# Cross-attention with keys and values taken as differences to the last key, scores waited for bank by bank, and probabilities turned two chunks to a bank

## The chip, the core and the metric

The kernel runs on one core of one Trainium2 chip. The metric is the device time of one execution in microseconds (us). The kernel before has a median of 1032.35 us over three runs (1031.74 to 1034.06).

Five engines work side by side, each through its own instructions in order: TensorE (PE, whose weight loads are listed as PEld), VectorE (DVE), ScalarE (ACT), GpSimd (POOL) and SyncE (SP), which issues the transfers. They meet only at semaphores: an instruction adds to one when it is done, and another engine waits until it has reached a count.

## The reference

The model keeps 64 batches of 32 tokens of width 128 and runs six layers over them: a cross-attention with 16 heads of width 8 over 257 context rows per batch, a self-attention, a soft mixture of experts, a second cross-attention over the same context, a comparison attention and a quantised feed-forward. The change is in the two cross-attentions alone:

```
q = split_heads(Q @ Wq.T + bq);  k = split_heads(K @ Wk.T + bk);  v = split_heads(V @ Wv.T + bv)
scores = einsum('bhqd,bhkd->bhqk', q, k) / sqrt(8)
attn = softmax(scores, axis=-1)
ctx = einsum('bhqk,bhkd->bhqd', attn, v)
return ctx @ Wo.T + bo
```

All data is f32. Q is the layer-normed token block, K and V are the context, 257 rows to a batch: 256 in two blocks of 128, and one more, the last key.

## The kernel before

**Tiles.** The tokens lie in 16 groups (`G`) of 128 rows, four batches (`BG`, index `b`) to a group. The 16 heads are four chunks (`NC`, index `c`) of four heads: with the four heads of a chunk side by side, q of a batch is a block of 128 columns (`q_bd`, built on POOL with a mask), and one matmul over 32 rows gives the scores of a chunk, 128 x 257, in PSUM bank `c` (0 to 3). Bank 4 (`KVB`) takes keys and values, banks 5 and 6 (`ONE` and `TWO`) take turned probabilities and small products, bank 7 (`OTB`) takes the outputs.

**One batch.** PE projects keys and values (`kv`, lines 267 to 277), DVE copies the values and adds their bias (`v_copy`), ACT copies the keys with their bias (`k_copy`). PE makes four score matmuls (`scores`, 279 to 288), once all four exponentials of the batch before are done (line 284). DVE takes the negated maximum of each chunk (`maxes`), ACT its exponential and row sum (`exps`). `turn(g, b, k)` transposes key block `k` of all four chunks, 4 x 128 x 128, into bank 5 for k = 0 and bank 6 for k = 1; DVE copies the first to SBUF and ACT the second (`pt_copy`). `pv` multiplies with the values, 32 output rows to a chunk.

**The last key.** Key 257 does not fit the two blocks. Its key vector comes from one matmul for all batches ahead of the groups (`kl_all`), and POOL puts it beside the others (line 633). Its values are projected with each group (line 263), get their bias on DVE (`vl_copy`) and are spread with `last_mask` on POOL (`last_blocks`, 652). Its probabilities are gathered on POOL (`last`, 638), turned on PE (`last_T`, 325), copied on ACT (462), and `last_values` (332) adds them to all four batches with four 128 x 128 matmuls.

**End of a group.** POOL spreads the reciprocal row sums (`rec_blocks`), PE turns them (`rec_T`), ACT copies them (`r_sb`), DVE multiplies (`scale_out`), POOL adds the four heads of a chunk position (`own_heads`), PE projects (`project_out`), DVE adds the residual (`update`).

**What sets the order.** The order on each engine is written out by hand in four functions `body(g, prev, cur, more)`, one for each engine, called by `over_groups` (lines 160 to 166): group 0, a loop over 1 to 14, group 15, and one call for what is left. A call works on group `g`, finishes `g - 1` and begins `g + 1`. Context comes in on SP's queue (`ctx_loads`, 1588), one transfer per batch, once the `kv` of the same batch of the group before has read the buffer.

## Time and profile before

| what | value |
|---|---|
| median of three runs | 1032.35 us |
| the profiled execution | 1032.15 us |
| its span, first to last instruction | 1030.3 us |
| PE / PEld busy | 900.1 / 600.1 us |
| DVE / ACT / POOL busy | 704.6 / 731.8 / 349.8 us |
| first cross-attention | about 13 to 260 us |
| second cross-attention | about 638 to 887 us |

The span is the stretch that the trace covers; 1.85 us of the profiled execution lie outside it. A busy time is the sum over an engine's instructions with overlap counted once; matmuls are pipelined and their ends are modelled, so what PE really issues is better read from the starts of its weight loads. In a loop round the trace repeats itself: 102.09 to 117.03 us is one group, 14.94 us, and the next one has the same length.

### The profile page before, as it was taken

The numbers are of one execution on the slowest core, as the hardware profiler recorded it, in microseconds if no ns is written. First come the engines' busy times: TensorE is split into PE (matmuls) and PEld (weight loads), VectorE is DVE, ScalarE is ACT, GpSimd is POOL, SyncE is SP. The second block draws the span as 40 slices with busy tenths as digits, with TensorE's granted clock in tenths as the row PEclk, the third lists the DMA queues.
The fourth block names the chain that finished last, engine by engine and source line by source line (L and its number), as shares of the span: only waits on it lengthen the run. The fifth ranks groups of instructions, "written<-read, shape, count | busy, mean of one in ns | idle before, by whom it ended". The sixth has DMA issues, their size and how long they took to land. (4 is left out here: it accounts for less than half of the span.)

```text
span 1030.3 us, 28625 instructions
## 1 busy us (share of the span) xinstructions
PE 900.1 (87%) x8424; PEld 600.1 (58%) x8426; DVE 704.6 (68%) x2031; ACT 731.8 (71%) x2053; POOL 349.8 (34%) x814
## 2 busy tenths in 40 slices
PE   6999999998788857999999997999999999793443
PEld 4777777776577732344443434777777777451111
DVE  4777777777588846555555442777777777586886
ACT  4888888886255525898888974888888888333555
POOL 3444535443567621110011001344544444331110
PEclk9999999999699967999999998999999999755555
DMA  6111111110000000000000000111111110000000
GB/s 217 37 36 36 31 37 34 36 36 22 1 1 0 0 1 1 1 1 1 2 1 1 2 1 17 33 35 36 36 36 36 33 34 15 1 1 0 1 20 21
DMA packets 23553, 22.84 MB, mean 22 GB/s; under 512 B 2240, under 2 KB 22848, under 8 KB 23376
## 3 DMA queue, kind: packets, MB, share of 16 engines
q1 hardware_dynamic: 23504, 22.22, 7.2%
q8 instruction: 26, 0.43, 0.2%
q14 instruction: 23, 0.19, 0.1%
HBM read 21.16 MB, written 1.05 MB: 22 GB/s over the span
## 5 line engine op out<-in xcount | busy, mean ns | idle before, releaser
L443 ACT ACTIVATE probs<-scores_ps,neg_max 128x257 f32<-128x257 f32 x512 | 237.7, 476 | 24.2 <-DVE neg_max L519 22.6
L519 DVE TENSOR_REDUCE neg_max<-scores_ps 128x1 f32<-128x257 f32 x512 | 183.4, 416 | 27.2 <-PE scores_ps L287 24.9
L223 POOL TENSOR_SCALAR veps<-mv 128x1 f32<-128x1 f32 x96 | 21.5, 224 | 369.3 <-DVE mv L217 369.1
L294 PE MATMUL bank<-cols_first,probs 128*128 128x128 f32 x1024 | 143.1, 277 | 1.3 <-DVE x_all L562 0.7
L1150 ACT ACTIVATE probs<-scores_ps 128x512 f32<-128x512 f32 x205 | 111.5, 616 | 23.2 <-PE scores_ps L1052 18.9
L294 PEld LDWEIGHTS bank<-cols_first,probs 128*128 128x128 f32 x1024 | 114.4, 141 | 19.7 <-issue 16.8
L443 ACT ACTIVATION_READ_ACCUMULATOR probs<-scores_ps,neg_max 128x1 f32 x512 | 104.8, 205 | 0.0
L287 PE MATMUL scores_ps<-kT,q_bd 32*128 32x257 f32 x1024 | 92.8, 432 | 5.2 <-ACT probs L443 5.2
L1052 PE MATMUL scores_ps<-xw,disp 32*128 32x512 f32 x410 | 85.3, 651 | 0.0
L652 POOL TENSOR_TENSOR vl_bd<-vl,last_mask 16x512 f32<-16x512 f32 x32 | 40.3, 1258 | 95.1 <-PE bank L332 95.1
L1061 PE MATMUL bank<-probs,combT 128*32 128x512 f32 x512 | 65.2, 602 | 0.6 <-ACT probs L1150 0.6
L630 POOL TENSOR_TENSOR q_bd<-qT,cols_first 128x128 f32<-128x128 f32 x128 | 51.5, 402 | 37.0 <-ACT qT L428 20.8
L531 DVE COPY pT<-bank 128x512 f32<-128x512 f32 x64 | 44.0, 688 | 25.9 <-PE bank L294 25.9
L450 ACT COPY pT<-bank 128x512 f32<-128x512 f32 x64 | 37.5, 586 | 30.5 <-PE bank L294 30.5
L1052 PE MATMUL bank<-xw,disp 32*128 32x512 f32 x102 | 57.5, 643 | 0.0
L225 POOL TENSOR_TENSOR rstd<-veps,pow_half 128x1 f32<-128x1 f32 x96 | 54.6, 569 | 8.0
L287 PEld LDWEIGHTS scores_ps<-kT,q_bd 32*128 32x128 f32 x1024 | 40.6, 185 | 28.0 <-issue 24.9
L531 DVE COPY pT_odd<-bank 128x512 f32<-128x512 f32 x64 | 43.9, 686 | 12.3 <-PE bank L294 12.2
L1465 PE MATMUL scores_ps<-identb,f_xq 128*128 128x128 bf16 x16 | 4.6, 287 | 49.3 <-DVE f_xq L1547 49.3
L644 POOL TENSOR_TENSOR rec_b<-row_rec,cols_first 128x512 f32<-128x512 f32 x32 | 33.6, 1049 | 30.6 <-DVE row_rec L526 30.5
L275 PEld LDWEIGHTS bank<-cols_last,ctxT 128*128 128x128 f32 x256 | 40.5, 199 | 3.8
L275 PEld LDWEIGHTS bank<-cols_first,ctxT 128*128 128x128 f32 x256 | 40.1, 198 | 3.7
(223 smaller groups left out, 2096.0 us busy)
## 6 DMA issues: line engine op xcount, KB each, us to landing
ctxT<-in_ctx_main SPq DMA_DIRECT2D x128, 128.0 KB, 2.0
cols_last<-in_cols_last SPq DMA_DIRECT2D x1, 1057.0 KB, 9.6
x_all<-in_x SPq DMA_DIRECT2D x1, 960.0 KB, 7.0
cols_moe<-in_cols_moe SPq DMA_DIRECT2D x1, 769.0 KB, 6.4
cols_self<-in_cols_self SPq DMA_DIRECT2D x1, 646.0 KB, 8.1
out_x<-x_all SPq DMA_DIRECT2D x1, 512.0 KB, 2.9
out_x<-x_all SPq DMA_DIRECT2D x1, 384.0 KB, 2.6
cols_first<-in_cols_first SPq DMA_DIRECT2D x1, 371.0 KB, 3.0
```

The source lines that it names most:

```text
L225: pool.tensor_tensor(rstd[:], veps[:], pow_half[:], ALU.pow).then_inc(s["ln_rstd"], 1)
L275: mm = pe.matmul(KVB[:, KM + k * D:KM + (k + 1) * D], ctxT[:, b, k * P:(k + 1) * P], W["wv"][:], start=True, stop=True)
L287: pe.matmul(bank[c][:, 0:KM + 1], q_bd[own, b].rearrange("p h q -> p (h q)"), kT[own, b, :], start=True, stop=True).then_inc(s["s_mm"], 1)
L294: mm = pe.transpose(PTB[k][:, c * P:(c + 1) * P], probs[:, b, c, k * P:(k + 1) * P], ident[:])
L443: nc.scalar.activation(probs[:, b, c, :], bank[c][:, 0:KM + 1], ACT.Exp, bias=neg_max[:, b, c:c + 1], scale=1.0, accum_out=row_sum[:, b, c ...
L519: dve.tensor_reduce(neg_max[:, b, c:c + 1], bank[c][:, 0:KM + 1], AX.X, ALU.max, negate=True).then_inc(s["mx_sb"], 1)
L531: dve.tensor_copy(probsT[b % 2][:, 0].rearrange("p c q -> p (c q)"), ONE[:, :]).then_inc(s["pt0_sb"], 1)
L630: pool.tensor_tensor(q_bd[:, b], qT[:, b * S:(b + 1) * S].unsqueeze(1).broadcast_to([P, HC, S]), head_mask[:].unsqueeze(2).broadcast_to([P ...
L652: pool.tensor_tensor(vl_bd[0:BG * NC], vl[:].unsqueeze(1).broadcast_to([BG * NC, BG, D]), last_mask[:].rearrange("p (b d) -> p b d", b=BG) ...
L1052: pe.matmul(RING[n % len(RING)][:, :], disp[own, g % 2, k * P:(k + 1) * P], xw[own, g % 2], start=True, stop=True).then_inc(s["m_h_mm"], 1)
L1061: mm = pe.matmul(bank[7][32 * b:32 * b + 32, :], combT[:, g % 2, k, 32 * b:32 * b + 32], h_act[:, k % 2, b], start=(k == 0), stop=(k == NK ...
L1150: nc.scalar.activation(h_act[:, k % 2, b], RING[n % len(RING)][:, :], ACT.Gelu).then_inc(s["m_h"], 1)
```

## The change

**Differences.** POOL subtracts the last context row from each of the 256 others, in the buffer where they landed (`difference`, one 128 x 256 instruction per batch), and `kv` waits for that in place of the transfer. Scores then differ from the old ones by the same amount in each column, which the softmax takes out; the last key's difference is zero, so that its column of `kT` holds the key bias alone, written once per layer. The last key's value, with the value bias, is projected for all batches ahead of the groups (`vl_all`) and added at the end of `own_heads`, with one more POOL instruction (`oP`). `last`, `last_T`, `last_values`, `last_blocks`, `vl_input`, `vl_copy`, the per-batch copy of the key column and the transfer of `last_mask` are gone. `v_copy` is a plain copy.

**Waits.** `scores` waits for the exponential of its own chunk of the batch before, ahead of each of the four matmuls. `turn(g, b, k)` turns both key blocks of chunks 2k and 2k + 1 and waits for these two chunks' exponentials.

**Order.** All four bodies are written anew; the statistics of the layer norm run two groups ahead (`far`), and the loop covers groups 1 to 13, with group 14 outside.

PE, from the start of a loop round before (the names are tiles: `probs` the exponentials, `bank` a PSUM bank, `pT` and `pT_odd` the turned probabilities of even and odd batches, `rec_b` the reciprocals):

```order
L287 MATMUL scores_ps<-kT,q_bd 128x257 x4
L347 REGISTER_ALU
L292 ISA
L294 MATMUL bank<-cols_first,probs 128x128 x8
L269 ISA
L271 REGISTER_ALU
L273 MATMUL bank<-ctxT,cols_first 128x256
L275 MATMUL bank<-cols_first,ctxT 128x128 x2
L318 MATMUL bank<-cols_first,rec_b 128x128 x4
L307 MATMUL bank<-pT,v_key 32x128 x8
L299 REGISTER_ALU
L307 MATMUL bank<-pT_odd,v_key 32x128 x8
```

and after, the same stretch with the waits:

```order
L282 ISA [waits qbd,kT_sb]
L283 MATMUL scores_ps<-kT,q_bd 128x257 [waits exp_sb]
L282 REGISTER_ALU
L283 MATMUL scores_ps<-kT,q_bd 128x257 [waits exp_sb]
L282 REGISTER_ALU
L283 MATMUL scores_ps<-kT,q_bd 128x257 [waits exp_sb]
L282 REGISTER_ALU
L283 MATMUL scores_ps<-kT,q_bd 128x257 [waits exp_sb]
L297 ISA
L305 MATMUL bank<-pT,v_key 32x128 [waits v_sb,pt1_sb,pt0_sb]
L305 MATMUL bank<-pT,v_key 32x128 x7
L288 ISA [waits pt0_sb]
```

The four score matmuls have a register instruction and a wait of their own between them, and the value matmuls of batch 2 follow them at once, where the transposes of batch 3 stood.

PE, the middle of a round before, where the last key is worked on (`p_last` its probabilities, `vl_bd` its spread values):

```order
L325 MATMUL bank<-cols_first,p_last 16x128
L292 REGISTER_ALU
L294 MATMUL bank<-cols_first,probs 128x128 x4
L271 REGISTER_ALU
L273 MATMUL bank<-ctxT,cols_first 128x256
L275 MATMUL bank<-cols_first,ctxT 128x128 x2
L332 MATMUL bank<-plT,vl_bd 128x128 x4
```

and after:

```order
L268 MATMUL bank<-ctxT,cols_first 128x256
L270 MATMUL bank<-cols_first,ctxT 128x128 x2
...
L291 MATMUL bank<-cols_first,probs 128x128 x8
...
L305 MATMUL bank<-pT_odd,v_key 32x128 x8
...
L254 MATMUL bank<-cols_first,xn 128x128
```

The five last-key matmuls are gone from here, and the value matmuls of batch 3 have moved down behind both turns of batch 0.

POOL, a loop round before, down to the first of four pairs of `q_bd` and `kT`:

```order
L638 COPY p_last<-probs 128x16
L644 TENSOR_TENSOR rec_b<-row_rec,cols_first 128x512
...
L622 COPY vl_in<-cols_first 128x16
...
L223 TENSOR_SCALAR veps<-mv 128x1
L225 TENSOR_TENSOR rstd<-veps,pow_half 128x1
L652 TENSOR_TENSOR vl_bd<-vl,last_mask 16x512
...
L242 TENSOR_TENSOR xb<-x_all,row_first 128x128
L661 TENSOR_TENSOR oH<-oT 128x256
L664 TENSOR_TENSOR oS<-oH 128x128
...
L630 TENSOR_TENSOR q_bd<-qT,cols_first 128x128
...
L633 COPY kT<-kl_all 128x1
```

and after, the round from its start (two differences stand where the first is shown) down to the residual's `xb`:

```order
L595 TENSOR_TENSOR rec_b<-row_rec,cols_first 128x512 [waits rt_mm]
L605 TENSOR_TENSOR oH<-oT 128x256 [waits ot_sb,om_sb]
L607 TENSOR_TENSOR oP<-oH 128x128 [waits oh_sb]
...
L610 TENSOR_TENSOR oS<-oP,vl_all 128x128
...
L578 TENSOR_TENSOR ctxT<-ctxT,cols_first 128x256
...
L587 TENSOR_TENSOR q_bd<-qT,cols_first 128x128 [waits s_mm]
...
L220 TENSOR_SCALAR veps<-mv 128x1 [waits ln_mv,x_loaded]
L222 TENSOR_TENSOR rstd<-veps,pow_half 128x1 [waits ln_veps]
...
L239 TENSOR_TENSOR xb<-x_all,row_first 128x128
```

`oH` now stands straight behind `rec_b`, so that all that follows it in the round (four differences, four `q_bd`, the layer norm's two) waits for the scaled output `oT` first.

The diff, with most removed lines left out (they are in the listing above):

```diff
-                pe.wait_ge(s["vlin"], n + 1)
-                pe.matmul(ONE[0:BG * NC, P:P + D], vl_in[:].rearrange("p b c -> p (b c)"), W["wv"][:],
-                          start=True, stop=True)
+                if not (isinstance(g, int) and g == 0):
+                    pe.wait_ge(s["pt0_sb"], BG * (G * l + g - 1) + 2)
                 pe.matmul(ONE[:, 0:P], W["wq"][:], xnT[:], start=True, stop=True).then_inc(s["q_mm"], 1)
 
             def kv(g, b):
                 n = BG * (G * l + g) + b
-                pe.wait_ge(ctx_ld[b], 16 * (G * l + g + 1))
+                pe.wait_ge(ctx_df[b], G * l + g + 1)
                 if not (isinstance(g, int) and g == 0 and b == 0):
                     pe.wait_ge(s["kT_sb"], n)
...
-                pe.wait_ge(s["exp_sb"], NC * n)
                 for c in range(NC):
                     own = slice(32 * c, 32 * c + 32)
+                    if not (isinstance(g, int) and g == 0 and b == 0 and l == 0):
+                        pe.wait_ge(s["exp_sb"], NC * (n - 1) + c + 1)
                     pe.matmul(bank[c][:, 0:KM + 1], q_bd[own, b].rearrange("p h q -> p (h q)"), kT[own, b, :],
                               start=True, stop=True).then_inc(s["s_mm"], 1)
 
             def turn(g, b, k):
                 n = BG * (G * l + g) + b
-                pe.wait_ge(s["exp_sb"], NC * n + NC)
-                for c in range(NC):
-                    mm = pe.transpose(PTB[k][:, c * P:(c + 1) * P], probs[:, b, c, k * P:(k + 1) * P], ident[:])
+                pe.wait_ge(s["exp_sb"], NC * n + 2 * k + 2)
+                for c in (2 * k, 2 * k + 1):
+                    for kb in range(KB):
+                        mm = pe.transpose(PTB[k][:, (c % 2 * KB + kb) * P:(c % 2 * KB + kb + 1) * P],
+                                          probs[:, b, c, kb * P:(kb + 1) * P], ident[:])
                 mm.then_inc(s["t0_mm" if k == 0 else "t1_mm"], 1)
 
...
+            def body(g, prev, cur, more, far):
 
                 n = BG * (G * l + g)
                 if cur:
                     scores(g, 0)
                 if prev:
+                    pv(g - 1, 2)
                     pe.wait_ge(s["pt0_sb"], n - 1)
                     turn(g - 1, 3, 0)
...
                 if cur:
                     kv(g, 2)
                 if prev:
+                    pe.wait_ge(s["pt1_sb"], n - 1)
+                    turn(g - 1, 3, 1)
                     rec_T(g - 1)
...
                 if cur:
                     scores(g, 1)
...
+                    kv(g, 3)
                     pe.wait_ge(s["r_sb"], G * l + g)
                     turn(g, 0, 0)
...
+                    pe.wait_ge(s["pt1_sb"], n)
+                    turn(g, 0, 1)
                 if prev:
...
+                    pv(g - 1, 3)
                 if more:
                     norm_T(g + 1)
                 if cur:
+                    scores(g, 2)
+                    pe.wait_ge(s["pt1_sb"], n + 1)
+                    turn(g, 1, 1)
+                    pe.wait_ge(s["pt0_sb"], n + 1)
+                    if more:
+                        pe.wait_ge(s["ln_xnT"], TURNS[ph] + g + 2)
+                    turn(g, 1, 0)
                     pv(g, 0)
                 if more:
+                    kv(g + 1, 0)
                     q_proj(g + 1)
...
                 if cur:
...
                     scores(g, 3)
                 if prev:
                     pe.wait_ge(s["pt1_sb"], n + (2 if cur else 0))
                     project_out(g - 1)
+                if cur:
+                    if more:
+                        pe.wait_ge(s["qT_sb"], G * l + g + 2)
+                    else:
+                        pe.wait_ge(s["pt0_sb"], n + 2)
+                    turn(g, 2, 0)
                 if more:
                     kv(g + 1, 1)
                 if cur:
...
                     pe.wait_ge(s["x_upd"], G * ph + g)
                     pe.wait_ge(s["pt1_sb"], n + 2)
                     turn(g, 2, 1)
+                    pv(g, 1)
 
             if l == 0:
                 pe.wait_ge(s["w_loaded"], 16 * NW_FIRST)
             else:
                 pe.wait_ge(s["x_upd"], G * ph)
...
+            pe.matmul(KVB[:, 0:NB], W["wv"][:], ctx_last[:], start=True, stop=True).then_inc(s["vl_mm"], 1)
...
 
             def exps(g, b, chunks=range(NC)):
                 n = BG * (G * l + g) + b
-                act.wait_ge(s["plast"], G * l + g)
                 for c in chunks:
                     act.wait_ge(s["mx_sb"], NC * n + c + 1)
...
+            def body(g, prev, cur, more, far):
                 if cur:
...
+                    exps(g, 0)
+                    k_copy(g, 2)
                 if prev:
                     rec_T(g - 1)
...
+                    pt_copy(g - 1, 3)
                 if cur:
                     exps(g, 1)
                     pt_copy(g, 0)
...
                 if more:
                     norm_T(g + 1)
                 if cur:
...
+                    k_copy(g, 3)
+                    exps(g, 2)
+                    pt_copy(g, 1)
                 if more:
                     q_copy(g + 1)
...
                     k_copy(g + 1, 0)
                 if cur:
...
             def pt_copy(g, b):
                 n = BG * (G * l + g) + b
                 dve.wait_ge(s["t0_mm"], n + 1)
...
+                dve.tensor_copy(probsT[b % 2][:, 0:NC // 2].rearrange("p c k q -> p (c k q)"), ONE[:, :]).then_inc(s["pt0_sb"], 1)
 
             def v_copy(g, b):
                 n = BG * (G * l + g) + b
...
+                dve.tensor_copy(v_key[:, b].rearrange("p k d -> p (k d)"), KVB[:, KM:KM + KB * D]).then_inc(s["v_sb"], 1)
+
+            def scale_out(g):
+
                 n = G * l + g
...
+                dve.wait_ge(s["pv_mm"], BG * (n + 1))
                 dve.wait_ge(s["r_sb"], n + 1)
                 dve.wait_ge(s["oh_sb"], n)
...
+            def body(g, prev, cur, more, far):
                 spare = l == 0 and cur and not more
+                first = not prev
                 if prev:
                     recip(g - 1)
                 if cur:
...
+                    maxes(g, 0)
+                if first:
+                    ln_stats(dve, ph, 1)
                 if prev:
                     pt_copy(g - 1, 3)
...
                 if spare:
                     slot_squares(dve)
                 if cur:
                     v_copy(g, 2)
                     maxes(g, 1)
+                    pt_copy(g, 0)
                     v_copy(g, 3)
...
+                if first:
+                    ln_apply(dve, ph, 1)
                 if prev:
                     scale_out(g - 1)
                 if cur:
                     maxes(g, 2)
...
                     pt_copy(g, 1)
                 if spare:
                     weight_sums(dve)
+                if far:
+                    ln_stats(dve, ph, g + 2)
+                if more:
+                    v_copy(g + 1, 0)
                 if cur:
...
+                    maxes(g, 3, (0, 1))
                 if prev:
                     update(g - 1)
                 if cur:
+                    maxes(g, 3, (2, 3))
                     pt_copy(g, 2)
+                if far:
+                    ln_apply(dve, ph, g + 2)
                 if more:
                     v_copy(g + 1, 1)
...
         def xattn_pool(pool, l):
             ph = 3 * l
 
...
+            def difference(g, b):
+
                 n = G * l + g
...
+                pool.wait_ge(ctx_ld[b], 16 * (n + 1))
+                pool.tensor_tensor(ctxT[:, b, :], ctxT[:, b, :],
+                                   ctx_last[:, bass.ds(BG * g + b, 1)].broadcast_to([P, KM]), ALU.subtract).then_inc(ctx_df[b], 1)
 
             def q_blocks(g, b, first=False):
 
                     pool.wait_ge(s["s_mm"], NC * (BG * (n - 1) + b + 1))
                 pool.tensor_tensor(q_bd[:, b],
                                    qT[:, b * S:(b + 1) * S].unsqueeze(1).broadcast_to([P, HC, S]),
...
+                                   head_mask[:].unsqueeze(2).broadcast_to([P, HC, S]), ALU.mult).then_inc(s["qbd"], 1)
 
             def own_heads(g):
 
                 n = G * l + g
                 pool.wait_ge(s["ot_sb"], n)
                 pool.tensor_tensor(oH[:], scaled[:, :, 0:HC // 2], scaled[:, :, HC // 2:HC], ALU.add).then_inc(s["oh_sb"], 1)
                 pool.wait_ge(s["oh_sb"], n + 1)
+                pool.tensor_tensor(oP[:], oH[:, :, 0], oH[:, :, 1], ALU.add).then_inc(s["op_sb"], 1)
+                pool.wait_ge(s["op_sb"], n + 1)
                 pool.wait_ge(s["out_mm"], n)
...
+                pool.tensor_tensor(oS[:], oP[:], vl_all[:, bass.ds(BG * g, BG)].unsqueeze(2).broadcast_to([P, BG, S]),
+                                   ALU.add).then_inc(s["ot_sb"], 1)
+
+            def body(g, prev, cur, more, far):
                 if prev:
...
                     rec_blocks(g - 1)
+                    own_heads(g - 1)
+                else:
+                    ln_pow(pool, ph, 1)
                 if more:
...
+                    difference(g + 1, 1)
+                    difference(g + 1, 2)
+                    q_blocks(g + 1, 0)
+                if far:
+                    ln_pow(pool, ph, g + 2)
                 if cur:
...
+                    add_bias(pool, ph, g, r_x[l]["bo"])
+                if far:
+                    difference(g + 2, 0)
+                if more:
+                    q_blocks(g + 1, 1)
+                    q_blocks(g + 1, 2)
+                    difference(g + 1, 3)
+                    q_blocks(g + 1, 3)
                 if l == 0 and cur and not more:
                     slot_rms(pool)
...
 
             if l == 0:
                 pool.memset(pow_half[:], -0.5).then_inc(s["pow_ready"], 1)
...
+                pool.wait_ge(s["pow_ready"], 1)
             ln_pow(pool, ph, 0)
             pool.wait_ge(s["w_loaded"], 16 * NW_FIRST)
...
+            if l:
+                pool.wait_ge(s["s_mm"], NC * BG * G)
+            for b in range(BG):
+                bk = pool.tensor_copy(kT[:, b, KM:KM + 1], b_x[l]["bk"][:])
+            bk.then_inc(s["bk_sb"], 1)
+            difference(0, 0)
+            difference(0, 1)
             for b in range(BG):
                 q_blocks(0, b, first=l == 0)
+            difference(0, 2)
+            difference(0, 3)
+            difference(1, 0)
             over_groups(pool, body)
 ```

## Rows read from the trace of the kernel before

**Rows 1.** The page: busy time of the engines, and the clock in 40 slices.

```profile
PE 900.1 (87%) x8424; PEld 600.1 (58%) x8426; DVE 704.6 (68%) x2031; ACT 731.8 (71%) x2053; POOL 349.8 (34%) x814
...
PEclk9999999999699967999999998999999999755555
```

**Rows 2.** Windows: stretch, its length, busy time of each engine, clock, DMA share, GB/s.

```profile
102.09:117.03 14.94, 14.94 (x173) 11.76 (x173) 11.56 (x32) 12.81 (x44) 7.03 (x17) 1.00 0.12 35
117.03:131.97 14.94, 14.94 (x173) 11.76 (x173) 11.56 (x32) 12.81 (x44) 7.03 (x17) 1.00 0.14 38
```

**Rows 3.** Waits, 60 to 240 us: engine, line, releaser: total us, times, longest us.

```profile
PEld scores_ps L287 <- issue: 8.4, 48, 0.2
...
PEld bank L339 <- ACT pT_odd L450: 4.0, 12, 0.3
...
ACT pT L450 <- PE bank L294: 12.0, 24, 0.5
```

**Rows 4.** Timeline of PE's weight loads in one round: start, us, operation, idle before.

```profile
102.09 0.31 PEld L287 LDWEIGHTS scores_ps<-kT,q_bd 32*128 32x128 f32 x8 [0.17 <-issue]
102.73 0.86 PEld L294 LDWEIGHTS bank<-cols_first,probs 128*128 128x128 f32 x8 [0.33 <-issue]
...
105.08 0.38 PEld L307 LDWEIGHTS bank<-pT,v_key 128*32 128x32 f32 x16 [0.17 <-issue]
105.43 0.46 PEld L307 LDWEIGHTS bank<-pT_odd,v_key 128*32 128x32 f32 x16
106.09 0.31 PEld L287 LDWEIGHTS scores_ps<-kT,q_bd 32*128 32x128 f32 x8 [0.20 <-issue]
...
106.74 0.47 PEld L294 LDWEIGHTS bank<-cols_first,probs 128*128 128x128 f32 x4
107.18 0.30 PEld L273 LDWEIGHTS bank<-ctxT,cols_first 128*128 128x128 f32 x2
...
108.06 0.97 PEld L332 LDWEIGHTS bank<-plT,vl_bd 128*128 128x128 f32 x8
108.95 0.47 PEld L294 LDWEIGHTS bank<-cols_first,probs 128*128 128x128 f32 x4
...
110.99 0.11 PEld L263 LDWEIGHTS bank<-cols_first,vl_in 128*16 128x16 f32 x2
111.31 0.30 PEld L265 LDWEIGHTS bank<-xnT,cols_first 128*128 128x128 f32 x2 [0.21 <-issue]
```

**Rows 5.** PE's queue, line 284, over the whole run: ns min/median/max.

```profile
L284 PEldq ALU_OP  x112: 36/36/42, 26.4 to 861.2; - x112
```

**Rows 6.** Timeline: scores to maximum to exponential, and the last exponential to scores.

```profile
106.82 1.42 DVE L519 TENSOR_REDUCE neg_max<-scores_ps 128x1 f32<-128x257 f32 x4 [0.61 <-PE scores_ps L287]
...
107.28 0.48 ACT L443 ACTIVATE probs<-scores_ps,neg_max 128x257 f32<-128x257 f32 x1
...
246.67 0.48 ACT L443 ACTIVATE probs<-scores_ps,neg_max 128x257 f32<-128x257 f32 x1
...
247.38 0.72 PE L287 MATMUL scores_ps<-kT,q_bd 32*128 32x257 f32 x8 [0.87 <-ACT probs L443]
```

**Rows 7.** POOL's groups in 102.09:117.03: busy us, mean ns of one, idle before.

```profile
L652 POOL TENSOR_TENSOR vl_bd<-vl,last_mask 16x512 f32<-16x512 f32 x1 | 1.3, 1260 | 3.0 <-PE bank L332 3.0
L644 POOL TENSOR_TENSOR rec_b<-row_rec,cols_first 128x512 f32<-128x512 f32 x1 | 1.1, 1050 | 1.0 <-DVE row_rec L526 1.0
L633 POOL COPY kT<-kl_all 128x1 f32 x4 | 0.7, 186 | 0.0
L661 POOL TENSOR_TENSOR oH<-oT 128x256 f32<-128x256 f32 x1 | 0.7, 717 | 0.0
...
L664 POOL TENSOR_TENSOR oS<-oH 128x128 f32<-128x128 f32 x1 | 0.5, 457 | 0.1
```

**Rows 8.** Transfers, and what the first matmul of PE waits for.

```profile
ctxT<-in_ctx_main SPq DMA_DIRECT2D x128, 128.0 KB, 2.0
...
5.56 0.50 PEld L405 LDWEIGHTS bank<-cols_first 128*128 128x128 f32 x2 [5.56 <-DMA last_mask<-in_last_mask]
```

192 lines of the change are left out of this document (32 added, 160 removed).

## The prediction

> **What bounds the kernel now.** I read the page first. PE is busy 87% of the span, ACT 71%, DVE 68%, POOL 34% [rows 1], and the clock digits stand at 9 in both cross-attentions but for their beginnings and ends, so the rounds in question run at 2.4 GHz. An average over six layers says little, so I looked at the windows of one loop round next. Two rounds in a row read alike: 14.94 us, with PE busy for all of it, ACT for 12.81, DVE for 11.56 and POOL for 7.03 [rows 2]. A modelled PE busy time can hide a wait, so the third view was the waits. Between 60 and 240 us PE's weight loads sat idle for "issue", in pieces of 0.2 us: 48 times ahead of the scores. The one wait put down to another engine is 0.3 us ahead of the output projection, 12 times [rows 3], and the same 0.33 us stands behind every block of scores whatever comes next. ACT and DVE are the ones that wait for PE, as in the 12.0 us of `pT` [rows 3]. The fourth view, the weight loads in order of time, confirms it [rows 4]: one block starts as the last ends. **PE's own queue is the bound, round after round**, and a round costs what PE issues.
>
> **Units of that queue**, each from one start to the next [rows 4]: a block of four score matmuls 102.09 to 102.73, 0.64 us; four transposes 106.74 to 107.18, 0.44; a `kv` 107.18 to 108.06, 0.88; a block of value matmuls 0.35, from 105.08 to 105.43. Where the array passes to 32-row or 32-column pieces there is a gap of 0.17 to 0.20 us [rows 4], and the space to the next block is about 0.13 more behind `pv`.
>
> **Part by part, for one round.**
>
> *Last key off PE.* `last_values` takes 108.06 to 108.95, 0.89 us. The projection of the last values takes 110.99 to 111.31, 0.32 us. `last_T` starts with the turn behind it (0.01 us). All lie in the queue that bounds. Together -1.22 us.
>
> *One more change of shape.* Before, `pv` of batches 2 and 3 stand together, three entries into 32 columns in all; after, all four stand apart. One more entry at 0.17 to 0.20, and one more exit; but batch 2 comes straight behind the scores, where 0.33 us of drain is in the 0.64 already. Bounds 0 and 0.35; I take 0.24, nearest to one entry and part of an exit.
>
> *Waits chunk by chunk.* Twelve register instructions more per round in PE's queue, 36 ns each [rows 5]: 0 if they are carried out while earlier matmuls stream, 0.43 if none is. In rows 4 the gap ahead of a block of scores is 0.17 to 0.20 whatever number of register instructions stands ahead of it, so the queue reads ahead. I take 0.05.
>
> So a round becomes 14.94 - 1.22 + 0.24 + 0.05 = 14.01 us, if nobody makes PE wait.
>
> **Does anybody?** I laid the new order out on these units with the first score matmul at 0. Scores of batch 1 come at 3.55, of 2 at 6.98, of 3 at 10.5, `pv` of batch 3 at 6.14, the next round at 14.0. From scores to their first maximum is 0.73 us, to the first exponential 0.46 more (106.09 to 106.82 to 107.28), and the four follow at 0.46 each; from the start of the fourth exponential to the scores that wait for it 0.71 (246.67 to 247.38) [rows 4, 6]. Exponentials of batch 0 thus start at 1.19 and allow the last chunk of batch 1 at 3.3, 0.3 ahead of PE. For batches 2 and 3 and the next batch 0, whose exponentials start at 4.8, 8.2 and 11.7, the room is about 0.15, 0.25 and 0.15 us. It is small, but what is late then is one chunk's matmul and not four. ACT loses `last_T`'s copy and would be occupied 12.6 of 14.0 us, DVE loses `vl_copy`, 11.3 of 14.0. `v_copy` without its bias I cost at no difference: it is still one pass over 256 columns from PSUM.
>
> *POOL.* It gains four differences. The nearest row is `oH`, the same 128 x 256 elements from SBUF, 0.72 us [rows 7]; the dearest that could be meant is `vl_bd` with 1.26 us for 512 elements. It gains `oP`, like `oS` 0.46 us, and loses `vl_bd` 1.26, four columns of `kT` 0.74, and 0.40 of two small copies. Sum: 7.03 + 2.88 + 0.46 - 2.40 = 8.0 us of 14.0. But its queue is now tied up: `own_heads` stands first behind `rec_b`, so everything else of the round starts once `oT` is there, at about 7.5 on my layout. From there `oH` to `rec_b` is 8.7 us of instructions and some 0.3 of waits for `qT`; `rec_b` ends at 16.5, that is 2.5 in the next round, and PE wants it at 2.9. Room 0.4 us, so cost nothing, held as a rival. The transfer that the first difference waits for is issued behind `kv` at 9.2 and takes 2.0 us to land [rows 8], about 12.5, while POOL reaches it at 12.8.
>
> **The sum.** 28 loop rounds x 0.93 = 26.0 us. Group 15 of each layer, the same PE work without register instructions: 2 x 0.9 = 1.8. Group 0 has no `last_values` and is held up by the latency of its own chain; it loses the 0.32: 2 x 0.3 = 0.6. Starts: PE waits for `last_mask` until 5.56 us [rows 8], with a smaller transfer left as the last: 0.5, bounds 0 and 1, and 0.3 ahead of the second layer's first `kv`. Behind the last group PE has `last_T`, its copy and `last_values` off the chain, but `pv` of batch 3 now follows a copy that ACT makes behind `r_sb`, and `oP` adds 0.5: I take 0. Everything behind the cross-attentions is the same work. In all 29.2 us. The profiled execution took 1032.15 us, of which 1.85 lie outside its span, unchanged: 1032.15 - 29.2 = 1003.0. The median shown is 0.2 above that execution, so 1003.2; I say **1003**.
>
> **Rivals.**
>
> *A. The four heads of a block come apart.* They are fast because they stream side by side. For it: a register instruction now stands between each two, and the room to the exponentials is 0.15 us. Against it: the queue reads ahead. A lone pass of 257 columns costs twice one of 128, 0.22 us (a quarter of 0.44, doubled), so eight in a row 1.74 instead of 0.64. If a quarter of that is lost, 0.27 x 4 = 1.1 a round, the round is 15.1: 28 x 0.16 lost, less 2.7 gained at the ends, 1034. Wholly apart, 4.4 a round, about 1130. TensorE: Matmul & The Clock Gate of the Trainium skill, in "Measured speedup vs the span model", gives 3.07x for four row tiles of 512 columns; by that figure the price wholly apart would be 0.64 x 2.07 x 4 = 5.3 a round. The trace's 1.74 / 0.64 = 2.7 says nearly as much, and it is a rule against this edit.
>
> *B. DVE and POOL get in each other's way.* POOL now works during the normalisation `xn`, which reads and writes SBUF, and with 1 us more. If `xn` waits for a difference (0.72 us), DVE's next maxima come up to 0.4 late, which the rooms of 0.15 to 0.3 don't cover: 0.1 to 0.3 us a round, 3 to 8 us, 1006 to 1011; twice a round, 1016. SBUF — State Buffer of the Trainium skill, section "SBUF: two separate sides", says that the port pair which the two share is locked for a whole instruction and the other blocks. No row of before shows a lengthened `xn`; no run here shows it yet.
>
> *C. POOL's chain becomes the bound: the slower case.* For it: the chain closes on itself, `oT`, `own_heads`, differences, `q_bd`, `rec_b`, turn, copy, `oT`: 9.0 us on POOL and 4.6 from `rec_b`'s turn to `oT` make 13.6. Against it: the `oH` row. If a difference costs 1.26 us, as the `vl_bd` row has, the cycle is 13.6 + 4 x 0.54 = 15.8, 0.8 over the old round: 28 x 0.8 less 2.7 = +20, 1052. It decides the sign above 1.1 us a difference (13.6 + 4 x 0.36 = 15.0).
>
> *D. All is hidden.* No price for the change of shape and for the registers: a round of 13.7, 8 us more, 994.
>
> **How the numbers follow.** Forecast 0.62, with its own range 997 to 1009; D 0.05; B 0.15; A in part 0.08, wholly 0.02; C 0.08. What a measurement of this kernel can tell from no change is 0.2%, 2.1 us. A in part covers 1020 to 1040: a third of it faster, a third the same, a third slower. Faster: 0.62 + 0.05 + 0.15 + 0.03 = 0.85, and 0.03 for a mixture of B and C that stays below; same 0.03; slower 0.09. The range 992 to 1019 holds forecast, D and B and leaves A and C out.
>
> **What will show it.** In the new profile: a loop round near 14.0 us between two first score blocks, and still no wait of PE's weight loads for another engine above 0.1 us in sum per round. `scores_ps` blocks of 0.64 us (A: 0.8 and more). The difference at 0.7 us (C: 1.1). `xn` at 0.34 us and the first maximum 0.73 behind the scores (B: late). `rec_b` done before PE wants its turn. The prediction is wrong if PE waits for ACT at the fourth chunk, if the round ends on POOL, or if the shape changes cost more than the 0.35 at most that I gave them.

## The result, and the profile after

The changed kernel takes 1020.5 us (median of 4 runs, 1017.24 to 1025.08); the kernel before took 1033.0 beside it (4 runs). The ratio is 0.9883, with a 95% interval of 0.9842 to 0.9923. It is faster, as forecast, but 1003 was forecast and the range ended at 1019. The profiled execution took 1017.24 us, its span is 1015.4. It is the fastest of the four (granted clock 0.903 against 0.892 to 0.895 in the others), so the stretches below add up to 14.9 us where the medians give 12.5.

The page of the changed kernel, busy times and clock, for [rows 1]:

```profile
PE 882.4 (87%) x8074; PEld 580.2 (57%) x8074; DVE 706.9 (70%) x1999; ACT 721.4 (71%) x2021; POOL 368.4 (36%) x756
...
PEclk9999999999699977999999998999999999655555
```

PE has lost some 350 matmuls and 18 us of busy time. The clock in both cross-attentions is what it was.

Two loop rounds and the round of group 14 as windows (stretch, length, busy of PE, PEld, DVE, ACT, POOL, clock, DMA share, GB/s), for [rows 2]:

```profile
101.35:115.94 14.59, 14.52 (x161) 11.21 (x161) 11.69 (x30) 12.50 (x44) 7.55 (x16) 1.00 0.13 36
115.94:130.53 14.59, 14.52 (x161) 11.21 (x161) 11.70 (x30) 12.51 (x44) 7.54 (x16) 1.00 0.12 36
217.96:231.89 13.93, 13.93 (x165) 10.69 (x161) 10.75 (x28) 12.42 (x44) 7.00 (x14) 1.00 0.13 40
```

This is the most telling view. A loop round lasts 14.59 us where 14.01 was forecast. But the changed loop ends at group 13, and group 14 is written out behind it: the same matmuls for PE in the same order, with constant counts in the waits. That round lasts 13.93, and the forecast without its register term is 13.96. So the matmuls alone don't cost the missing 0.66 us; the experiments below ask what in the loop does.

Where is it? PE's weight loads in order of time over the same round, for [rows 4]:

```profile
101.35 0.64 PEld L283 LDWEIGHTS scores_ps<-kT,q_bd 32*128 32x128 f32 x8 [0.33 <-ACT probs L422]
102.32 0.38 PEld L305 LDWEIGHTS bank<-pT,v_key 128*32 128x32 f32 x16 [0.33 <-issue]
102.89 0.42 PEld L291 LDWEIGHTS bank<-cols_first,probs 128*128 128x128 f32 x4 [0.20 <-issue]
...
105.23 0.31 PEld L283 LDWEIGHTS scores_ps<-kT,q_bd 32*128 32x128 f32 x8 [0.17 <-issue]
105.88 0.30 PEld L268 LDWEIGHTS bank<-ctxT,cols_first 128*128 128x128 f32 x2 [0.33 <-ACT kT L415]
...
108.40 0.14 PEld L254 LDWEIGHTS bank<-cols_first,xn 128*128 128x128 f32 x1 [0.20 <-issue]
108.66 0.52 PEld L283 LDWEIGHTS scores_ps<-kT,q_bd 32*128 32x128 f32 x8
109.51 0.86 PEld L291 LDWEIGHTS bank<-cols_first,probs 128*128 128x128 f32 x8 [0.33 <-issue]
...
112.41 0.31 PEld L283 LDWEIGHTS scores_ps<-kT,q_bd 32*128 32x128 f32 x8
113.06 0.30 PEld L322 LDWEIGHTS bank<-cols_first,oS 128*128 128x128 f32 x2 [0.33 <-issue]
```

Before, each block of four score matmuls had its eight weight loads inside 0.31 us and took 0.64 to the next block. Batches 1 and 3 still do: 105.23 to 105.88, 112.41 to 113.06. Batch 0 has its loads spread over 0.64 and takes 101.35 to 102.32, 0.97. Batch 2 has 0.52 and takes 108.66 to 109.51, 0.85. The gap ahead of batch 0 is 0.33 instead of 0.17 to 0.20. So 0.32 + 0.21 + 0.13 = 0.66 us, which is the whole of it.

The row puts the gap down to `probs`, that is to an exponential. ACT's last two instructions of batch 3 ahead of it say otherwise (start, length):

```profile
100.38 0.48 ACT L422 ACTIVATE probs<-scores_ps,neg_max 128x257 f32<-128x257 f32 x1
100.74 0.21 ACT L422 ACTIVATION_READ_ACCUMULATOR probs<-scores_ps,neg_max 128x1 f32 x1
```

They end at 100.95, 0.4 us before the first score matmul: the named releaser had long been done. What does stand between the matmuls is seen in the instructions of PE's queue on line 282, the wait inside the loop over the four chunks of heads (ns min/median/max, first and last start, over the whole run):

```profile
L282 PEldq ALU_OP  x312: 32/32/42, 28.0 to 832.8; - x156
L282 PEldq FUSED_REGOPS  x104: 37/40/57, 27.8 to 832.5; - x104
```

That is three ALU_OP and one FUSED_REGOPS for each of the 104 blocks in the loops (4 x 13 x 2), each of some 35 ns. They calculate the counts to wait for. When do they run? The same line in three short windows, around the blocks of batch 0, of batch 1 and of batch 2:

```profile
L282 PEldq ALU_OP  x3: 32/32/36, 101.4 to 101.6; - x3
...
L282 PEldq ALU_OP  x3: 32/32/32, 104.7 to 104.9; - x3
...
L282 PEldq ALU_OP  x3: 32/32/32, 108.6 to 108.8; - x3
```

Ahead of batch 1, whose first load is at 105.23, the queue has carried out all of them by 104.9: it is ahead of the matmuls, and the block stays whole. For batch 0 they run from 101.4 to 101.6, behind the first load at 101.35, and for batch 2 from 108.6 to 108.8, around the first load at 108.66. They start 0.1 us apart although each lasts 32 ns, and so do the four matmuls, which the prediction calls the four heads of a block.

Other expectations of the prediction read as follows, in rows of waits (60 to 220 us), of the round's POOL groups (busy, mean ns) and of the tile `xn`, the layer-normed tokens:

```profile
POOL oH L605 <- DVE oT L510: 68.7, 11, 6.3
...
L578 POOL TENSOR_TENSOR ctxT<-ctxT,cols_first 128x256 f32<-128x256 f32 x4 | 2.4, 612 | 0.0
...
L230 DVE TENSOR_SCALAR xn<-x_all,mv,rstd x9: 544/547/549, 71.5 to 188.2; 128x128 f32 x9
```

The difference costs 0.61 us (0.72 taken). `xn` takes 0.55 instead of 0.34, but is off PE's path in the loop. `own_heads` waits 6.3 us for `oT`; the layout had 5.0 (2.5 to 7.5).

The span by stretches, each end read as the start of a first score block or of the last `x_all` update of a layer (before, after, difference in us):

| stretch | before | after | gained | forecast |
|---|---|---|---|---|
| start to first scores | 13.02 | 12.08 | 0.94 | 0.5 |
| group 0, both layers | 14.38 + 16.52 | 15.99 + 14.91 | 0.0 | 0.6 |
| groups 1 to 14, first layer | 209.15 | 203.81 | 5.3 | 13.0 |
| groups 1 to 14, second layer | 210.17 | 204.13 | 6.0 | 13.0 |
| group 15 and tail, both layers | 23.19 + 21.69 | 23.76 + 21.82 | -0.7 | 1.8 |
| last update of layer one to second layer's scores | 378.69 | 375.57 | 3.1 | 0.3 |
| last update to the end | 143.49 | 143.35 | 0.1 | 0 |

The sum is 14.9. The rounds brought 11.4 instead of 26.0, and that is the error. The 3.1 us between the cross-attentions I don't count for the change, but for the 0.3 that was forecast there and can't be told apart. It is the self-attention and the experts, with the same work, and it takes 380.90 us at a granted clock of 0.92 in one of the experiments below (e3) and 376.79 at 0.93 in another (e8), though both have the same instructions there.

### The profile page after: what moved, and what is told of

It reads as the page before. It is cut to its first block and busy times, and to the rows that moved or that the text cites. A ratio compares the mean times of both kernels' runs of the same rounds, so it can differ in the third digit from the quotient of the medians.

```text
span 1015.4 us, 27640 instructions
## 1 busy us (share of the span) xinstructions
PE 882.4 (87%) x8074; PEld 580.2 (57%) x8074; DVE 706.9 (70%) x1999; ACT 721.4 (71%) x2021; POOL 368.4 (36%) x756
## 5 line engine op out<-in xcount | busy, mean ns | idle before, releaser
L422 ACT ACTIVATE probs<-scores_ps,neg_max 128x257 f32<-128x257 f32 x512 | 236.1, 474 | 28.4 <-DVE neg_max L483 28.1
L291 PE MATMUL bank<-cols_first,probs 128*128 128x128 f32 x1024 | 147.6, 276 | 0.8 <-DVE x_all L517 0.8
L291 PEld LDWEIGHTS bank<-cols_first,probs 128*128 128x128 f32 x1024 | 115.7, 141 | 19.1 <-issue 16.5
L283 PE MATMUL scores_ps<-kT,q_bd 32*128 32x257 f32 x1024 | 111.4, 432 | 2.0
L422 ACT ACTIVATION_READ_ACCUMULATOR probs<-scores_ps,neg_max 128x1 f32 x512 | 104.2, 203 | 0.0
L605 POOL TENSOR_TENSOR oH<-oT 128x256 f32<-128x256 f32 x32 | 23.2, 725 | 194.2 <-DVE oT L510 194.2
L502 DVE COPY v_key<-bank 128x256 f32<-128x256 f32 x128 | 54.3, 425 | 48.4 <-PE bank L270 30.8
L578 POOL TENSOR_TENSOR ctxT<-ctxT,cols_first 128x256 f32<-128x256 f32 x128 | 77.0, 612 | 10.4 <-DMA ctxT<-in_ctx_main 10.4
L283 PEld LDWEIGHTS scores_ps<-kT,q_bd 32*128 32x128 f32 x1024 | 58.1, 185 | 24.7 <-ACT probs L422 9.7
L415 ACT ACTIVATE kT<-bank,cols_first 128x256 f32<-128x256 f32 x64 | 30.4, 474 | 20.8 <-DVE v_key L502 20.4
L268 PE MATMUL bank<-ctxT,cols_first 128*128 128x256 f32 x128 | 43.0, 419 | 1.8 <-ACT kT L415 1.8
## 6 DMA issues: line engine op xcount, KB each, us to landing
ctxT<-in_ctx_main SPq DMA_DIRECT2D x128, 128.0 KB, 2.0
```

The source lines that it names most:

```text
L283: pe.matmul(bank[c][:, 0:KM + 1], q_bd[own, b].rearrange("p h q -> p (h q)"), kT[own, b, :], start=True, stop=True).then_inc(s["s_mm"], 1)
L291: mm = pe.transpose(PTB[k][:, (c % 2 * KB + kb) * P:(c % 2 * KB + kb + 1) * P], probs[:, b, c, kb * P:(kb + 1) * P], ident[:])
L422: nc.scalar.activation(probs[:, b, c, :], bank[c][:, 0:KM + 1], ACT.Exp, bias=neg_max[:, b, c:c + 1], scale=1.0, accum_out=row_sum[:, b, c ...
L502: dve.tensor_copy(v_key[:, b].rearrange("p k d -> p (k d)"), KVB[:, KM:KM + KB * D]).then_inc(s["v_sb"], 1)
L578: pool.tensor_tensor(ctxT[:, b, :], ctxT[:, b, :], ctx_last[:, bass.ds(BG * g + b, 1)].broadcast_to([P, KM]), ALU.subtract).then_inc(ctx_d ...
```

## Experiments

Every ratio is to the kernel before, run beside; that of the changed kernel is 0.9883. e1, e3, e5, e6, e8 and e9 are edits of the changed kernel, e2, e4, e7 and e10 of the kernel before.

Theory R, after the first look: the register instructions between the four score matmuls pull them apart where PE's queue holds nothing else. Its rivals: the exponentials are late (E), POOL or its shared way to SBUF holds something up (P), or a round in this order can't be shorter (O).

### e1, e9: the waits or the register instructions

e1 gives the changed kernel one wait for each block again:

```diff
+                pe.wait_ge(s["exp_sb"], NC * n)
                 for c in range(NC):
...
-                    if not (isinstance(g, int) and g == 0 and b == 0 and l == 0):
-                        pe.wait_ge(s["exp_sb"], NC * (n - 1) + c + 1)
```

> The changed kernel with one wait for the four exponentials ahead of each block of scores, as before the change, and all else as changed. Theory R (the three register instructions between the four score matmuls, carried out where PE's queue holds nothing, pull the heads apart at the first and third block of a round): the blocks at 0.97 and 0.85 us fall to about 0.65, the loop round from 14.59 to 14.05-14.15 us, the time by 12 to 15 us to about 1005. Rival E (the blocks are long because exponentials come late, which waiting chunk by chunk softens): the round becomes longer than 14.6 us, the time 1020 or more.

Measured: 1007.46 us, ratio 0.9777 (0.9745 to 0.981). A round lasts 14.06. Rows of one, batches 0, 1 and 2:

```profile
100.15 0.32 PEld L282 LDWEIGHTS scores_ps<-kT,q_bd 32*128 32x128 f32 x8 [0.32 <-ACT probs L421]
100.80 0.38 PEld L304 LDWEIGHTS bank<-pT,v_key 128*32 128x32 f32 x16 [0.33 <-issue]
...
103.72 0.31 PEld L282 LDWEIGHTS scores_ps<-kT,q_bd 32*128 32x128 f32 x8 [0.17 <-issue]
...
107.15 0.31 PEld L282 LDWEIGHTS scores_ps<-kT,q_bd 32*128 32x128 f32 x8
107.80 0.86 PEld L290 LDWEIGHTS bank<-cols_first,probs 128*128 128x128 f32 x8 [0.33 <-issue]
```

All blocks are back at 0.65. The block's own wait for the last exponential costs nothing, so the finer wait had nothing to gain here.

e9 keeps the four waits, all for the same count, so that nothing is calculated between them:

```diff
-                        pe.wait_ge(s["exp_sb"], NC * (n - 1) + c + 1)
+                        pe.wait_ge(s["exp_sb"], NC * n)
```

> The changed kernel where each of the four score matmuls waits, but all four for the same count (all exponentials of the batch before), so that the three waits stay and the three register instructions between them go. Theory R (the register instructions are the price): as with one wait for the block, blocks at 0.65 us, round 14.06 us, 1005 to 1009 us. Rival W (a wait of its own on a matmul is the price): first and third block stay at 0.97 and 0.85 us, round 14.6 us, 1017 to 1021 us.

Measured: 1007.79 us, ratio 0.977 (0.9729 to 0.981), round 14.06. The row of the same line for it:

```profile
L282 PEldq ALU_OP  x104: 36/36/42, 27.9 to 822.4; - x104
```

One register instruction to a block in place of four. Four waits without them cost what one wait costs: the price of 0.53 us lies in the register instructions. E falls with both runs.

### e2: the same waits in the kernel before

```diff
-                pe.wait_ge(s["exp_sb"], NC * n)
                 for c in range(NC):
                     own = slice(32 * c, 32 * c + 32)
+                    if not (isinstance(g, int) and g == 0 and b == 0 and l == 0):
+                        pe.wait_ge(s["exp_sb"], NC * (n - 1) + c + 1)
```

> The kernel before with the wait chunk by chunk ahead of each score matmul, and nothing else changed. Theory R: the blocks behind which PE's queue is full (after value matmuls, after transposes) stay at 0.64 us, the one at the loop's head grows by about 0.3, so the round goes from 14.94 to 15.2-15.3 us and the time up by 8 to 12 us. Rival E: scores start earlier, no block is longer, the round is the same or shorter, 1025 to 1033 us.

Measured: 1031.34 us, ratio 0.999 (0.9975 to 1.0005), round 14.94. A miss for theory R as it stood. Its queue instructions, and batch 0 of a round:

```profile
L287 PEldq ALU_OP  x336: 32/32/42, 26.2 to 861.2; - x168
L287 PEldq FUSED_REGOPS  x112: 37/37/57, 26.0 to 860.8; - x112
...
101.71 0.31 PEld L288 LDWEIGHTS scores_ps<-kT,q_bd 32*128 32x128 f32 x8 [0.17 <-issue]
102.35 0.85 PEld L295 LDWEIGHTS bank<-cols_first,probs 128*128 128x128 f32 x8 [0.33 <-issue]
```

Three and one to a block, 112 blocks, as in the changed kernel, and no block longer than 0.66. So the instructions alone aren't the price; what stands ahead of them matters. In the order of before, eight transposes (0.86 us) stand ahead of batch 0, and the queue reads through the branch and the four register instructions in that time. The window of this block shows it: the last of them starts at 101.6, and the loads at 101.71.

```profile
L287 PEldq ALU_OP  x3: 32/32/36, 101.3 to 101.6; - x3
```

In the changed order it is `pv` of batch 1, 0.38 us of small matmuls, and ahead of batch 2 `pv` of batch 3 and a lone transpose.

### e3, e8: no registers at all

e3 writes PE's rounds of the changed kernel out, e8 those of PE, ACT, DVE and POOL:

```diff
+        def over_groups_unrolled(body):
+            for g in range(G + 1):
+                body(g, g > 0, g < G, g < G - 1, g < G - 2)
...
-            over_groups(pe, body)
+            over_groups_unrolled(body)
```

> The changed kernel with PE's 17 calls of the group body written out one after the other (no loop, all counts constant, no register instruction on PE); the other engines keep their loops. Theory R: every round is 13.9 to 14.0 us, as the one of group 14 already is in the changed kernel (13.93), so 26 rounds lose 0.66 us each, 17 us, to 1001-1005 us. Rival (group 14 is short because the other engines run without loops or without work for a further group there): the rounds stay at 14.4-14.6 us, 1015-1020 us. If fetching the longer program costs PE something, single rounds are longer at irregular places.

> The changed kernel with the group bodies of all four engines written out, no loop and no register instruction on any. Theory R: PE's round is 13.93 us, as with PE alone written out, with single longer rounds where an engine waits for its program to be fetched (PE alone: 14.1 to 14.3 in some rounds); 1001 to 1007 us. Rival: the loops of ACT, DVE and POOL held PE up as well, rounds below 13.9 us and below 1000 us; or fetching four long programs costs more than the loops, over 1010 us.

Measured: e3 1006.03 us, ratio 0.976 (0.9727 to 0.9793); e8 1004.04, ratio 0.9737 (0.9699 to 0.9774). A window of e8, and one row of e3:

```profile
97.64:111.57 13.93, 13.93 (x165) 10.68 (x162) 11.35 (x30) 12.42 (x44) 7.57 (x16) 1.00 0.14 39
```

```profile
114.80 0.42 PEld L321 LDWEIGHTS bank<-cols_first,rec_b 128*128 128x128 f32 x4 [0.38 <-POOL rec_b L600]
```

With constants in the waits PE does this order in 13.93 us, nearly round after round: O falls, and so do E and P as a bound of 14.59. The 0.13 us between e1 and e8 is the gap ahead of batch 0, 0.32 in the loop and 0.20 written out (0.20 in e3 as well). At that place the loop has its branch in PE's queue, here over the whole run of the changed kernel, and register instructions around it; the two weren't taken out one by one.

```profile
L159 PEldq COMPARE_BRANCH  x26: 83/215/233, 42.2 to 835.9; - x26
```

e3 ends 1 us above the 1001 to 1005 that were expected. Some of its rounds last 14.1 to 14.3, and there PE waits for `rec_b`. Some 3 us ahead of one such wait, at 114.80, POOL had waited 1.00 us for a transfer of context, and all that follows it there came late, `rec_b` too:

```profile
111.46 0.61 POOL L583 TENSOR_TENSOR ctxT<-ctxT,cols_first 128x256 f32<-128x256 f32 x1 [1.00 <-DMA ctxT<-in_ctx_main]
```

Between 60 and 220 us both waits occur four times. In e8 POOL waits so twice, 0.7 us at most, and the wait for `rec_b` is gone from PE's rows. What made those transfers late isn't shown. e8 has the lowest median here, 16.5 us under the changed kernel (15 by the ratios), at the price of a longer program; but the intervals of e8, e3, e1 and e9 overlap, so it's the rounds that show what the loop costs, and not the medians.

### e4: the same done to the kernel before

> The kernel before with PE's rounds written out instead of looped, no other change. Theory R (register instructions cost PE time only where its queue has nothing read ahead, which rounds of before have nowhere but at their 0.33 us gaps ahead of the scores): a round stays at 14.94, at most the 15.01 of the second layer falls to 14.94; in all 1028 to 1033. Rival (every loop round of PE pays for its branch and registers, before as after): rounds shorten by 0.3 us or more, in all below 1023; then most of what the unrolled after gained is not owed to the change at all.

Measured: 1031.36 us, ratio 0.9982 (0.9958 to 1.0006). PE's rounds written out as in e3:

```profile
102.15:117.09 14.94, 14.94 (x173) 11.76 (x172) 11.56 (x32) 12.83 (x44) 7.04 (x17) 1.00 0.11 34
```

14.94 as in the loop; in the second layer 15.01 fell to 14.94. The looping costs the old order next to nothing, 0.07 us a round of the second layer. What e3 and e8 gained was a price that came with the change.

### e5: which blocks pay

The lone transpose goes behind the scores of batch 2:

```diff
+                if cur:
+                    scores(g, 2)
                 if more:
                     norm_T(g + 1)
                 if cur:
-                    scores(g, 2)
```

> The changed kernel with the transpose of the normalised tokens behind the third block of scores in place of ahead of it, so that this block follows the sixteen weight loads of the value matmuls. Theory R: PE's queue is then full when the block's register instructions come, the block falls from 0.85 to about 0.65 us, the round from 14.59 to about 14.4, the time by 4 to 6 us. Rival (the excess belongs to that block's place in the dependencies, not to what stands ahead of it): the block stays at 0.85 us or the round at 14.6 us.

Measured: 1015.68 us, ratio 0.985 (0.9817 to 0.9884); a round lasts 14.54. Rows of batches 2 and 3:

```profile
107.90 0.32 PEld L283 LDWEIGHTS scores_ps<-kT,q_bd 32*128 32x128 f32 x8 [0.20 <-ACT probs L423]
108.55 0.14 PEld L254 LDWEIGHTS bank<-cols_first,xn 128*128 128x128 f32 x1 [0.33 <-issue]
108.61 0.47 PEld L291 LDWEIGHTS bank<-cols_first,probs 128*128 128x128 f32 x4
109.33 0.42 PEld L291 LDWEIGHTS bank<-cols_first,probs 128*128 128x128 f32 x4 [0.24 <-issue]
...
111.79 0.38 PEld L283 LDWEIGHTS scores_ps<-kT,q_bd 32*128 32x128 f32 x8
112.50 0.30 PEld L322 LDWEIGHTS bank<-cols_first,oS 128*128 128x128 f32 x2 [0.33 <-issue]
```

Batch 2 is back at 0.65, as expected, but batch 3 has risen to 0.71 and a gap of 0.24 has come between two transposes. Of the 0.21 only 0.05 is gained; the round was expected at 14.4. So the 4.8 us by the medians, though inside the expected 4 to 6, aren't owed to the rounds (26 x 0.05 = 1.3). The gap has its own cause: with the transpose, ACT's copy of it came later too, and the second turn of batch 1 waits for that copy:

```profile
108.99 0.27 ACT L403 COPY xnT<-bank 128x128 f32<-128x128 f32 x1 [0.66 <-PE bank L254]
```

It ends at 109.26, the next load is at 109.33. That what stands ahead of a block decides is shown, and it isn't length alone: batch 0 with 0.97 and batch 2 with 0.65 both stand behind one `pv` of 0.38 here. The queue's time tells them apart. Ahead of batch 2 there is no branch, and the register instructions are through just in time:

```profile
L282 PEldq ALU_OP  x3: 32/32/32, 107.6 to 107.8; - x3
```

The loads come at 107.90. For batch 3 the last of them starts at 111.8, with the first load at 111.79, and that block is the one of 0.71.

### e6: POOL's part

The difference is taken of 1 column of 256 only, so the keys and values of the other 255 are not made relative to the last one.

```diff
-                pool.tensor_tensor(ctxT[:, b, :], ctxT[:, b, :],
-                                   ctx_last[:, bass.ds(BG * g + b, 1)].broadcast_to([P, KM]), ALU.subtract).then_inc(ctx_df[b], 1)
+                pool.tensor_tensor(ctxT[:, b, 0:1], ctxT[:, b, 0:1],
+                                   ctx_last[:, bass.ds(BG * g + b, 1)], ALU.subtract).then_inc(ctx_df[b], 1)
```

> The changed kernel with the difference taken in one column of 256 only, so that the other keys and values are not shifted (part of the computation is left out); POOL's four instructions fall from 0.61 to about 0.2 us each. Theory R: POOL has room, PE's queue is the bound, round 14.59 us and 1017 to 1021 us as changed. Rival B and C of the prediction (POOL's work holds DVE up, or its chain is the bound): the round falls below 14.5 us, 1015 us or less; the normalisation on DVE goes from 0.55 back to 0.34 us in any case if it is POOL that lengthens it.

Measured: 1020.59 us, ratio 0.9895 (0.9852 to 0.9938), the loop round 14.59 as in the changed kernel. The instruction fell from 612 ns to

```profile
L578 POOL TENSOR_TENSOR ctxT<-ctxT,cols_first x38: 188/192/195, 68.2 to 199.7; 128x1 f32<-128x1 f32 x38
```

POOL has 1.7 us less to do in a round, and the round doesn't move. P falls, and with it rivals B and C of the prediction as far as the differences go. For the rest of POOL's work e8 speaks, where POOL is busy 7.57 us of rounds of 13.93.

### e7, e10: the last key's matmuls, alone

e7 is the kernel before with one of the four matmuls of `last_values`: the last key's values reach one batch in four.

```diff
-                for b in range(BG):
+                for b in range(BG - 1, BG):
```

> The kernel before with one of the four matmuls that add the last key's values (three of four batches miss that part). Theory R (PE's queue is the bound of a round and each matmul taken out comes back in full): the round falls by three quarters of 0.89, from 14.94 to 14.27 us, the time by about 20 to 1010-1014 us. Rival (another engine's chain is close behind and takes over): less than half of that, 1022 us or more.

Measured: 1054.0 us, ratio 1.0225 (1.0185 to 1.0264). **Less work, and 2% slower**, where the rival had only a smaller gain: a round takes 15.75 us, although PE has 0.66 less to do. DVE, POOL and PE in one round:

```profile
112.83 1.34 DVE L233 TENSOR_SCALAR xn<-x_all,mv,rstd 128x128 f32 x1
...
112.82 1.26 POOL L652 TENSOR_TENSOR vl_bd<-vl,last_mask 16x512 f32<-16x512 f32 x1 [2.35 <-PE bank L332]
...
113.39 0.31 PEld L287 LDWEIGHTS scores_ps<-kT,q_bd 32*128 32x128 f32 x8 [0.52 <-ACT probs L443]
114.88 0.14 PEld L257 LDWEIGHTS bank<-cols_first,xn 128*128 128x128 f32 x1 [1.18 <-DVE xn L233]
```

`vl_bd` may start once `last_values` has read the tile. Three matmuls fewer, and it starts 0.01 us ahead of `xn`. `xn` then takes 1.34 us instead of the 0.34 it takes before, which is `vl_bd`'s 1.26 and a little, and PE's transpose of `xn` waits 1.18 us. SBUF — State Buffer of the Trainium skill, section "SBUF: two separate sides", says that a GpSimd instruction which starts first keeps the port pair it shares with VectorE for its whole length. The trace agrees in that `xn` ends only behind `vl_bd`, at 114.17 against 114.08; but the 0.09 us between the two ends is less than `xn`'s own 0.34, so the rows don't show it blocked from its start to that point.

e10 takes that out: the same kernel, and `vl_bd` waits until `xn` is done.

```diff
+                if more:
+                    pool.wait_ge(s["ln_xn"], G * ph + g + 2)
                 if cur:
                     last_blocks(g)
```

> The kernel before with one of the four last_values matmuls (part of the values is left out, as in the run e7_before_one_last), and POOL's vl_bd now waits until xn of the next group is done. Theory L (the slow rounds of that run came from vl_bd lying over xn on DVE and POOL's shared way to SBUF; PE's queue is the bound otherwise): xn is back at about 0.34 us, PE's three missing matmuls show in full, a round is 14.94 - 0.66 = 14.28 us, in all 1012 to 1015. Rival (the shorter queue of PE itself is not worth its time, because some other engine bounds the round, or the lateness of xn has another cause): xn stays above 1 us or the round stays above 14.8, in all over 1028.

Measured: 1022.23 us, ratio 0.9885 (0.9851 to 0.992): between the two theories. A round takes 14.75.

```profile
L233 DVE TENSOR_SCALAR xn<-x_all,mv,rstd x5: 336/337/339, 63.7 to 122.7; 128x128 f32 x5
...
108.49 0.31 PEld L287 LDWEIGHTS scores_ps<-kT,q_bd 32*128 32x128 f32 x8 [0.52 <-ACT probs L443]
109.14 0.14 PEld L257 LDWEIGHTS bank<-cols_first,xn 128*128 128x128 f32 x1 [0.33 <-issue]
109.58 0.41 PEld L307 LDWEIGHTS bank<-pT,v_key 128*32 128x32 f32 x16 [0.31 <-issue]
```

`xn` is back at 0.34: that the overlap made it long is shown. But only 0.19 of the 0.66 us came home. PE has 0.66 us less ahead of the scores of batch 2 now, and 0.35 of it goes into a wait for the exponentials of batch 1 (0.52 in the row, against 0.17 before); here the named releaser is the true one, ACT's last instruction ends 0.05 us ahead. And `pv` comes 0.44 behind the transpose instead of 0.27. In the old order the last key's matmuls were cover for ACT; taken out by themselves, three quarters of them bring back less than a third of their time. In the changed order the last key is gone, and group 14 lasts 13.93; that it takes the new order for this is my reading, no run has the last key off PE in the old one.

## Why the prediction missed, point by point

- **PE's queue is the bound.** Right, before and after: PE is busy 14.52 of 14.59 and 13.93 of 13.93.
- **Last key off PE, -1.22, and one more change of shape, +0.24.** Right in sum: 13.96 forecast for the matmuls, 13.93 measured in group 14 and in all of e8's steady rounds. The two terms were not measured apart.
- **Waits chunk by chunk, +0.05, bounds 0 and 0.43.** This step failed. The loop pays 0.66 us for register instructions and its branch: 0.53 between the four matmuls of a block (e1 and e9 take it away) and 0.13 in the gap ahead of batch 0 (e8 does). Two errors stand in it. "The queue reads ahead" was read from gaps in the old order, where the queue has eight or four transposes or the two `pv` of batches 2 and 3 to get ahead in, and then used for an order that puts a single `pv` behind the loop's branch, or a single `pv` and a lone transpose, there. And the upper bound counted the instructions' own 36 ns. What counts is the time that each takes in the queue, some 0.11 us: once the queue is no longer ahead, they push matmuls that stream side by side apart by that much. The loads of four heads go from 0.31 to 0.64 us, 0.11 for each of three distances. Twelve at 0.11 would have made the upper bound 1.3 us. Rival A had the mechanism, with a quarter of the overlap lost, 0.27 a block at all four blocks. It was 0.32 and 0.21 at two of them. Its sign came as written, blocks of 0.8 us and more. It deserved more than the 0.08 it got, since its sizes between nothing and 0.27 x 4 were left without a case.
- **Nobody makes PE wait.** Right for the loop. The rooms of 0.15 to 0.3 us for the exponentials were about right in the prediction's own measure: from the start of the fourth exponential to the scores of batch 0 it is 0.97 us, 0.26 more than the 0.71 taken for it, and part of that is there because PE comes late. The waits by chunk, which were meant to make small rooms safe, had nothing to hide: with the coarse wait e1 loses nothing.
- **POOL.** 7.55 us of 14.59 instead of 8.0 of 14.0, with 0.61 a difference. The prediction's 8.7 us of instructions from `oH` to `rec_b` doesn't fit its own sum of 8.0 for the whole round. Rival C didn't come (e6). That a transfer of context 1 us late is enough to make PE wait for this chain is seen in e3.
- **Rival B.** `xn` did grow, from 0.34 to 0.55, and it cost nothing in the loop. With a difference of one column it still has 0.48, so most of the growth isn't owed to the differences; the `q_bd` that POOL works on beside it is the likely cause, which wasn't tried. In e8, with the same work on POOL, it is 0.37 (median of ten). `xn` held to the end of a POOL instruction was seen in e7 only.
- **Ends.** 0.5 was forecast for the first start, 0.9 came; the 0.3 of the second lies in the stretch with the clock. Group 0 and the tails were forecast at +2.4 and came at -0.7. In the first layer group 0 takes 15.99 us instead of 14.38, and PE waits for the next group's `xn` in it:

```profile
21.15 0.14 PEld L254 LDWEIGHTS bank<-cols_first,xn 128*128 128x128 f32 x1 [2.70 <-DVE xn L230]
```

and the 0.9 that group 15 should have given is lost again behind it. These misses and the 3.1 us of clock nearly cancel (3.5 gained outside groups 1 to 14, 3.2 forecast), so the sum of the ends came out by luck. The rivals took 2.7 for the same ends, half a microsecond off their own sum.

Left open: why the second layer's loop rounds vary (14.60, 14.65, 14.71; the blocks of batches 0 and 2 and the gap ahead of batch 0 vary with them), and where exactly the tail lost its 0.9. Neither was tried.

## What to carry to other kernels

A bound read from "the queue reads ahead" holds for the order in which it was read: before adding waits whose counts are calculated in a loop, look at what streams ahead of them, compare the starts of the queue's register instructions with the start of the first load behind them, and keep calculated counts from between matmuls that run side by side (one wait for the last count, or rounds written out). A finer wait is worth something only where the coarse one is late; here the last exponential was done 0.4 us before. A wait that the profile puts down to an engine is to be held against that engine's last end. And taking work off the bounding engine can move another engine's start onto a shared port: check what the freed buffer lets start, and beside what.

## What I had not expected of the hardware

- A register instruction of 32 to 36 ns between two of four concurrent matmuls moved them 0.11 us apart where the queue was not ahead (the loads of four heads over 0.64 us instead of 0.31), and nothing where it was, as behind eight transposes of 0.86 us (e2).
- A 128 x 128 normalisation of 0.34 us took 1.34 us behind a POOL instruction of 1.26 us that began 0.01 us earlier, and a kernel with less work became 2% slower by it.
- A loop's branch of 215 ns with the register instructions around it shows as some 0.13 us of PE's time behind `pv` (0.32 against 0.20 us of gap), and behind eight transposes as nothing in the first layer and 0.07 us in the second (e4).
